# GNN kernel: attention weights of all eight pieces spread from fp32 scores with 32 selection matrices

**Profile.** One profiled execution on the slowest core, in us unless ns is written; L12 is line 12 of the kernel. 1 busy time (PEld: TensorE's weight loads), 2 busy tenths in 40 slices (PEclk: granted clock), 3 DMA queues, 4 the chain that ended last, 5 costly groups with the idle time before them and its releaser, 6 DMA issues.

```text
span 2299.9 us, 13527 instructions
## 1 busy us (share of the span) xinstructions
PE 975.0 (42%) x3702; PEld 577.4 (25%) x3702; DVE 1234.2 (54%) x2399; ACT 507.2 (22%) x890; POOL 1495.2 (65%) x1462
## 2 busy tenths in 40 slices
PE   0101011755425676595666665866653466000000
PEld 0000000323312443243234423544432233000000
DVE  8777988868785833368352643777775521000000
ACT  0100000221105742101343232655441122000000
POOL 7777677777777677102760077677772777777777
PEclk9999999986568998797887787988876788555555
DMA  3741122221112320001111107233320000000000
GB/s 105 294 127 45 50 41 51 39 48 25 56 40 58 100 72 13 12 11 59 30 48 56 44 24 175 84 93 95 91 74 27 10 12 11 12 11 11 11 11 10
DMA packets 129349, 125.62 MB, mean 55 GB/s; under 512 B 79500, under 2 KB 99600, under 8 KB 129016
## 3 DMA queue, kind: packets, MB, share of 16 engines
q0 software_dynamic: 46208, 37.50, 8.2%
q1 hardware_dynamic: 43746, 58.29, 7.7%
q10 hardware_dynamic: 39312, 28.91, 4.2%
HBM read 59.44 MB, written 65.95 MB: 55 GB/s over the span
## 4 chain that ended last, share of the span: by engine, by line
POOL 47%; issue 18%; PE 17%; DVE 11%; ACT 4%; DMA 2%; POOLq 1%; DVEq 0%; ACTq 0%; SPq 0%
POOL big L578 18%; POOL out L588 17%; PE ps L953 10%; POOL work L578 4%; POOL work L583 4%; DVE big L1652 2%; DVE rest L1492 2%; POOL row L588 2%; POOL upd L588 2%; ACT big L734 1%; DVE rest L1493 1%; PE ps L981 1%; PE ps L1024 1%; ACT work L698 1%; PE ps L1019 1%
## 5 line engine op out<-in xcount | busy, mean ns | idle before, releaser
L583 POOL DMA_INDIRECT work<-table,from x132 | 151.6, 1149 | 314.5 <-issue 189.7
L588 POOL DMA_INDIRECT out<-big,src_end x196 | 202.7, 1034 | 102.3 <-issue 62.1
L578 POOL DMA_INDIRECT big<-in_x,src_id x196 | 205.5, 1048 | 68.2 <-issue 67.9
L578 POOL DMA_INDIRECT big<-attN,edge_id x196 | 194.4, 992 | 72.3 <-issue 61.2
L588 POOL DMA_INDIRECT out<-big,dst_end x196 | 192.6, 983 | 66.2 <-issue 64.8
L578 POOL DMA_INDIRECT big<-in_x,big x200 | 195.2, 976 | 61.7 <-issue 61.7
L1065 PE MATMUL ps<-ident,rest 128*128 128x128 f32 x160 | 47.2, 416 | 368.2 <-DVEq L1485 365.5
L1747 DVE SCALAR_TENSOR_TENSOR big<-ps,cols,work 128x896 f32<-128x896 f32 x42 | 48.3, 1150 | 253.6 <-ACT work L703 253.6
L1492 DVE TENSOR_TENSOR rest<-rest 128x128 f32<-128x128 f32 (+1 forms) x510 | 171.5, 336 | 17.6
L1493 DVE TENSOR_TENSOR rest<-rest 128x128 f32<-128x128 f32 (+1 forms) x510 | 165.4, 324 | 0.0
L578 POOL DMA_INDIRECT big<-row,src_row x112 | 117.8, 1052 | 47.5 <-issue 47.5
(11 more groups left out here) (353 smaller groups left out, 2696.6 us busy)
## 6 DMA issues: line engine op xcount, KB each, us to landing
row<-work SPq DMA_DIRECT2D x7, 1792.0 KB
table<-work SPq DMA_DIRECT2D x21, 448.0 KB, 2.5
rest<-in_x ACTq DMA_DIRECT2D x34, 256.0 KB, 3.3
out<-rest ACTq DMA_DIRECT2D x34, 256.0 KB, 2.1
attN<-big SPq DMA_DIRECT2D x8, 988.8 KB
work<-upd SPq DMA_DIRECT2D x14, 448.0 KB, 3.4
row<-big SPq DMA_DIRECT2D x7, 896.0 KB, 8.3
big<-in_x ACTq DMA_DIRECT2D x15, 256.0 KB, 3.0
```

The source lines that it names most:

```text
L578: nc.gpsimd.indirect_dma_start(out=o, out_offset=None, in_=t, in_offset=bass.IndirectOffsetOnAxis(ap=index[:, m:m + 1], axis=0)).then_inc( ...
L583: nc.gpsimd.indirect_dma_start(out=o, out_offset=None, in_=t, in_offset=bass.IndirectOffsetOnAxis(ap=index[:, m:m + 1], axis=0), bounds_ch ...
L588: nc.gpsimd.indirect_dma_start(out=t, out_offset=bass.IndirectOffsetOnAxis(ap=index[:, m:m + 1], axis=0), in_=i, in_offset=None, bounds_ch ...
```

**Timings so far.**

| | before |
|---|---|
| median of three runs | 2301.45 us |
| the profiled execution | 2301.64 us (span of its trace 2299.9 us) |
| TensorE busy | 975.0 us (42%) |
| VectorE busy | 1234.2 us (54%) |
| ScalarE busy | 507.2 us (22%) |
| GpSimd busy | 1495.2 us (65%) |
| attention stage, from its first spread to its last `wH` product | about 972 to 1050 us of the span |

**Computes.**

```python
hp = jnp.einsum('nf,hfo->hno', h, w)                       # 4 heads, 32 features each
e = leaky_relu(a_src[:, src] + a_dst[:, dst] + fc_b[0], 0.2)
e = jnp.exp(e - segment_max(e.T, src)[src].T)
att = e / segment_sum(e.T, src)[src].T                     # one weight per head and edge
msg = att[:, :, None] * hp[:, dst, :]                      # the weight goes to all 32 features
agg = segment_sum(msg, src)                                # per head, then the mean over heads
```

**Patch.** All 16 stages spread from the fp32 tile `sc_`. There are 32 selection matrices of 128 x 128 instead of 8; `wSel`, `marks`, the three-part split, the write to memory, the twelve reads back and the wait for them are gone.

```diff
@@ views
-        wSel = rest[0:PARTS * C * HEADS, 2 * SUB * P:2 * SUB * P + HEADS * P // 2].bitcast(BF16).rearrange("p (h m) -> p h m", h=HEADS)
-        marks = rest[0:PARTS * C * HEADS, 3 * SUB * P:3 * SUB * P + C * HEADS]
-        wDir = rest[:, 3 * SUB * P + 64:3 * SUB * P + 64 + 2 * HEADS * P].rearrange("p (g m) -> p g m", g=2 * HEADS)
+        wDir = rest[:, 2 * SUB * P:2 * SUB * P + SUB * HEADS * P].rearrange("p (g m) -> p g m", g=SUB * HEADS)
@@ SyncE
-                if L == 1:
-                    sp.wait_ge(cut_rdy, 1)
-                    sp.dma_start(att_d, cut).then_inc(parts_out, 16)
-                    sp.wait_ge(parts_out, 16)
-                    for a in range(PARTS):
-                        for c in range(C):
-                            row = (a * C + c) * HEADS
-                            sp.dma_start(parts[row:row + HEADS, :, :],
-                                         att_d[F * c:F * c + F, a, :].rearrange("(k h) w -> h k w", h=HEADS)).then_inc(parts_in, 16)
@@ TensorE
             def spread(l, g):
                 k, h = divmod(g, HEADS)
-                if k == 0:
-                    mm(ps[l][0], wDir[:, HEADS * l + h, :], sc_).then_inc(pe_n[l], 1)
-                else:
-                    pe.wait_ge(parts_in, 16 * PARTS * C)
-                    mm(ps[l][0], wSel[:, h, :], parts[:, 2 * k + l, :]).then_inc(pe_n[l], 1)
+                mm(ps[l][0], wDir[:, HEADS * (2 * k + l) + h, :], sc_).then_inc(pe_n[l], 1)
@@ VectorE, after the second sort
-            link(v.tensor_reduce(marks, ident[0:PARTS * C * HEADS, 0:PARTS * C * HEADS].rearrange("p (a m) -> p m a", a=PARTS), AXX, ALU.add))
-            v.tensor_copy(wSel.rearrange("p h (c f) -> p c h f", f=F),
-                          marks.rearrange("p (c h o) -> p c h o", c=C, o=1).to_broadcast([PARTS * C * HEADS, C, HEADS, F]))
...
-            for l in range(2):
-                for h in range(HEADS):
-                    v.tensor_copy(wDir[:, HEADS * l + h, :].rearrange("p (c f) -> p c f", f=F),
-                                  ident[:, :].rearrange("p (c r) -> p c r", r=F)[:, :, HEADS * l + h:HEADS * l + h + 1].to_broadcast([P, C, F]))
+            for g in range(SUB * HEADS):
+                v.tensor_copy(wDir[:, g, :].rearrange("p (c f) -> p c f", f=F),
+                              ident[:, :].rearrange("p (c r) -> p c r", r=F)[:, :, g:g + 1].to_broadcast([P, C, F]))
@@ VectorE, after the softmax
             dve.sem_inc(att_rdy, 1)
-            link(v.tensor_copy(cut[:, 0, :], sc_))
-            link(v.tensor_tensor(sm_, sc_, cut[:, 0, :], ALU.subtract))
-            link(v.tensor_copy(cut[:, 1, :], sm_))
-            v.tensor_tensor(cut[:, 2, :], sm_, cut[:, 1, :], ALU.subtract).then_inc(cut_rdy, 1)
```

More of the change, by code:

```diff
@@ L204, in build @@
         upd = dram("upd", (ROWS, F))
-        att_d = dram("att_parts", (P, PARTS, SW), BF16)
         sorted_d = [dram(f"sorted{i}", (HALF + 2, 1)) for i in range(2)]
@@ L279, in build @@
         sc_, mx_, tm_, sm_ = (T1[:, m * SW:(m + 1) * SW] for m in range(4))
-        cut = T1[:, SW:SW + PARTS * SW // 2].bitcast(BF16).rearrange("p (a w) -> p a w", a=PARTS)
-        parts = T1[0:PARTS * C * HEADS, 4 * SW:4 * SW + SUB * SW // 2].bitcast(BF16).rearrange("p (k w) -> p k w", k=SUB)
         rowb = X3[0][0:1, 0:2 * P + 1]
@@ L334, in build @@
         sum_rdy, sum_inv = sem("sum_ready"), sem("sum_inverse")
-        cut_rdy = sem("cut_ready")
-        att_rdy, parts_out, parts_in = sem("att_ready"), sem("att_parts_out"), sem("att_parts_in")
+        att_rdy = sem("att_ready")
         fix_n = sem("prefix_ready")
```

**Estimate beforehand.** The prediction took TensorE to pace the attention stage and VectorE the chain after the sort. It summed 12.9 us for spreads, 2.9 for copies, less 0.2 for the removed detour, to 15.6 us more: 2317 us, range 2310 to 2324.

**Outcome.** Change in run time: +0.74%.

The changed kernel took 2320.62 us, the median of four runs (2319.18 to 2325.8), against 2300.82 us before, four runs: a ratio of 1.0074 with a 95% interval of 1.0044 to 1.0103, so 0.4 to 1.0% slower. The profiled execution took 2319.18 us, with a span of 2317.4 us.

What follows compares the result with a forecast made beforehand.

Steps and rivals of the forecast that it cites:

- TensorE sets the pace of the stage: Attention stage: TensorE sets the pace and stands on the chain that ends last; no size of its own.
- 24 spreads at 0.68 us more, part of it in idle time, 12.9 us in all: Attention stage: fp32 spreads add 16.3 us of TensorE work, partly filling idle time; three pairs cost 12.9 us.
- The wait behind the scans stays at about 1.2 us, the shorter ones go: Changes of pieces: TensorE's 1.31 us wait behind the second scan stays about 1.2; copies no longer hold up wH products.
- The split into parts and the trip through memory held up nothing, 0 to 0.4 us: Attention stage: removing four VectorE split operations and the memory trip gains 0 to 0.4 us, since nothing waits for them.
- 24 more selection copies cost 4.2 us, the two removed operations give back 1.3, net 2.9 us: After the sort, on VectorE's chain: added copies less two removed operations cost net 2.9 us, with no slack behind.
- Everything behind the stage shifts along: After the attention stage: everything hangs on its result and starts later by the same delay; no further cost.
- The strongest way to the other side: Attention stage: VectorE's copies and scans pace pairs, leaving 5 to 9 us, about 2308 us; within 0.5% had chance 0.17.

**Why the prediction was right, and where its terms were off.**

The prediction said 2317 us, 2310 to 2324, and slower by over 0.5% with a chance of 0.8. The time was 2320.62 us, against 2300.82 us before. The main cause of the longer time is that TensorE, which paces the attention stage, spends more on 24 of its 32 spreads: as fp32 products a spread and a wH product take 2.64 us together, where with bf16 spreads of 48 rows they took 1.95. That stage grew from 79.9 to 93.5 us, and with these spreads alone, on the eight matrices of the kernel before, it took 93.4 us and the kernel 2320.5 us against 2303.2. A smaller part, 2.8 us, comes from building 32 matrices instead of eight on VectorE, which sets the pace right after the sort.

- **TensorE sets the pace of the stage: right.** VectorE's multiplications waited 23.5 us for TensorE before and 40.3 us after.
- **24 spreads at 0.68 us more, part of it in idle time, 12.9 us in all: mechanism right, the term 0.7 us small.** The stage grew by 13.6 us. A pair of pieces (eight spreads and eight wH products) took 22.42 us, forecast 22.2 (17.9 before). The prediction charged three equal pairs of 4.3 us; the stage really grew by 1.7 us ahead of the first forward scan (two of the 24 spreads lie there), twice by 4.5 us, and by 2.9 us in the last pair. The sum nearly agrees because the same 24 spreads are counted.
- **The wait behind the scans stays at about 1.2 us, the shorter ones go: right.** In each of three changes of pieces TensorE waited 1.09 to 1.15 us there instead of 1.31, and the waits for VectorE's copies (2.6 us in all) are gone.
- **The split into parts and the trip through memory held up nothing, 0 to 0.4 us: right, it was nothing.** VectorE's third multiplication starts 6.32 us after the first spread before and 6.42 us after.
- **24 more selection copies cost 4.2 us, the two removed operations give back 1.3, net 2.9 us: both terms too large, and the net near by luck.** The block grew from 1.39 us for eight copies to 4.55 us for 32 (4.87 in a second trace of the same kernel), so one more copy costs 0.13 to 0.15 us and 24 cost 3.2 to 3.5; the eighth part of the short block, 0.17 us, was too much. The removed operations gave back 0.78 us: they had taken 1.25, but without them the memset behind them waits 0.60 us for the cast before. The changed operations alone net 2.4 us; the stretch grew by 2.8 because small operations in it that were not changed took 0.4 us longer in this trace. With 22 more copies and nothing else changed this stretch became 3.2 us longer, and all of it was still there at the first spread, so nothing behind it had slack to swallow it, as predicted.
- **Everything behind the stage shifts along: right within what varies.** The rest of the span was 4.6 us shorter in one trace of the changed kernel and 2.6 us longer in another.

The forecast sum was 15.6 us and the changed stretches of the traces give 16.4. The medians give 19.8 us, and 20.9 us in a second set of runs, with intervals of 10 to 24 and 13 to 27 us. The 3.4 and 4.5 us between are not explained. They lie inside the intervals, and in code that is the same in all kernels the stretch up to the sort's end varied by 11 us over seven traces (619.2 to 630.6 us), among them 6.3 us between two traces of the same kernel. But the kernel with fp32 spreads on eight matrices stood above its stretches too, by 4.4 us (17.3 against 12.9). That no small fixed cost hides there isn't shown.

The strongest way to the other side, that VectorE's copies and scans are the pace, did not come about. It could be priced from the profile before: a change of pieces held TensorE up for only 2.3 us of 17.9.

The comparison that the prediction did not make is between the 48-row and a 128-row bf16 spread. With 32 bf16 matrices of 128 rows and the weights rounded once, which leaves out their low bits, a spread and a wH product together take 1.65 us and the kernel 2293.6 us against 2303.2 (ratio 0.9932 to 0.9972). So at 128 rows fp32 costs 0.98 us a spread (2.63 - 1.65). The change paid 0.68 of it, because it left the 48 rows at the same time, which cost 0.30 us: the same bf16 kernel with 48 rows in place of 128 was back at 1.95 us and took 2302.1 us.

At a granted clock of 1.00 the bf16 spread of 784 columns took 0.33 us and the fp32 one 1.32 us, four times as long. The Trainium skill ("FP8 and Floating Point Precision", TensorE Precision Notes) says that a true fp32 product makes four passes through the array. The trace agrees, by these two durations.

**What to carry to other kernels.**

Before removing a detour (split, store, load), look whether anything waits for it; here nothing did, and the detour had bought cheaper bf16 products on the engine that paces the stage. Price such a change by the distance from product to product in steady stages of the same trace, once in each type, and add the whole block of the stage rather than equal parts. Price added small copies by the slope between two block sizes, where a trace has both, rather than by dividing one short block: here 0.13 to 0.15 us instead of 0.17.

**What the runs showed of the hardware that was not expected.**

- A bf16 product of 48 rows and 784 columns between fp32 products of 128 rows is not cheaper but dearer than one of 128 rows: 1.95 us against 1.65 us for a spread and a wH product together, with nothing changed but the rows. The load of the 48-row matrix started only with its product, where the 128-row load started 0.23 us ahead of it. The Trainium skill ("TensorEngine Tiling (Array Packing)", Key Properties) says that changing the tiling mode drains TensorE. A drain of that kind would look like this, but which mode the 48-row product runs in is not in the trace, so the reason stays open.
- The same code in the same kernel took different time from run to run, by 6.3 us up to the sort's end. The granted clock differed in the sort, 0.76 before and 0.67 after over some 90 us, but that does not order the traces: with 0.65 there, the kernel with bf16 spreads of 128 rows ended its sort as early as the kernel before (619.15 and 619.32 us). So a difference of 0.3% between two traces has to be looked for in the stretches that were changed, not in the span.
